# Attention on one core: three of ten units transposed by VectorE and a bounce through DRAM

### Which function is being tuned?

```python
# layer 0: 4 heads of 64
qkv = xt @ Wp.T + bp                        # xt: (B, 1024, 256)
attn = softmax(einsum('bihd,bjhd->bijh', q, k) * 64**-0.5, axis=2)
res = einsum('bijh,bjhd->bihd', attn, v).reshape(B, -1, 256) @ Wo.T + bo + xt
# layer 1: one head of 256, after a group norm over 8 groups
h = group_norm(x, norm_w, norm_b)
q, k, v = split(einsum('oc,bchw->bohw', qkv_w, h), 3)
attn = softmax(einsum('bnc,bcm->bnm', q, k) * 256**-0.5, axis=-1)
out = x + einsum('oc,bchw->bohw', proj_w, attn_times_v) + proj_b
```

### What was edited?

Three units of an image, ("H", 2, 0) and both of the second layer, take another way from the exponential to the high and low parts. ScalarE writes the exponentials with the keys regrouped; VectorE transposes the tile in place in 32x32 blocks; SyncE sends it to DRAM in four pieces and fetches it back in one, with the 32x32 blocks in their transposed places. The high part is then taken from SBUF, one slot later than before. These tiles aren't divided: the reciprocals of the sums are spread over the partitions by four transposes on TensorE per unit, copied by ScalarE, and VectorE multiplies the result of the unit by them. All low parts stay on VectorE (`POOL_LOWER` is empty). The fetched tiles lie in the first head pair's q and k tensors, or in half of `probs`.

```diff
+MOVED = (("H", 2, 0), ("L", 0, 1), ("L", 0, 0))
+POOL_LOWER = {("H", 2, 0): (), ("L", 0, 1): (), ("L", 0, 0): ()}
...
+def split_jts(slots, s):
+    here = lambda k: jts(slots, k) if slots[k]["tile"] else []
+    out = here(s) if not moved(slots[s]["tile"]) else []
+    if s and moved(slots[s - 1]["tile"]):
+        out = here(s - 1) + out
+    if s == len(slots) - 1 and moved(slots[s]["tile"]):
+        out += here(s)
+    return out
...
+            def send(tile, then_read=None):
+                u, it, _ = tile
+                sp.wait_ge(turned, at.of("turned", tile))
+                rows = bounce[stat_col(u, it)].rearrange("(b r) (q x) -> q r b x", b=4, q=4)
+                for q in range(4):
+                    if q == 3 and then_read:
+                        lower_read(sp, at, then_read)
+                    sp.dma_start(rows[q], probs[32 * q:32 * q + 32, buf(u, it), :].rearrange("p (b x) -> p b x", b=4)
+                                 ).then_inc(sent[it % 2], 16)
+            def fetch(tile):
+                u, it, _ = tile
+                sp.wait_ge(sent[it % 2], SENT * at.of(f"sent{it % 2}", tile))
+                sp.dma_start(turned_tiles(u)[:, it, :], bounce[stat_col(u, it)]).then_inc(back[u[2]], 16)
+            def turn_unit(u):
+                t = [(u, it, 0) for it in range(IT)]
+                send(t[0])
+                send(t[1], ("H", 2, 0) if u == ("L", 0, 0) and kind == BODY else None)
+                fetch(t[0])
+                send(t[2])
+                fetch(t[1])
+                send(t[3])
+                fetch(t[2])
+                fetch(t[3])
...
# TensorE
+                    if first and u in MOVED:
+                        pe.wait_ge(rden_unit, at.of("rden_unit", u))
+                        for q in range(IT):
+                            col = stat_col(u, q)
+                            last = nc.tensor.transpose(rden_bank(u)[:, q * P:(q + 1) * P],
+                                                       rden_m[:, col:col + 1].to_broadcast([P, P]), ident[:, :])
+                        last.then_inc(spread_full, 1)
...
-                if sl["tile"]:
+                if sl["tile"] and not moved(sl["tile"]):
                     transposes(s)
...
# ScalarE
+                if moved(tile):
+                    dst = dst.rearrange("p (b j r) -> p j b r", b=4, j=JT)
+                    src = src.rearrange("p (j b r) -> p j b r", b=4, j=JT)
...
+            def take_spread(u):
+                act.wait_ge(spread_full, at.of("spread_full", u))
...
+                upper(rden_all[:, :], rden_bank(u)[:, :]).then_inc(spread_taken, 1)
...
+                    if u in MOVED:
+                        act.wait_ge(back[u[2]], BACK * at.of(f"back{u[2]}", u))
+                        dst, src = dst.rearrange("p (q c) -> p q c", c=32), turned_keys(u, jt)
...
# VectorE
+            def turn(tile):
+                u, it, _ = tile
+                dve.wait_ge(exp_done, at.of("exp_done", tile))
+                block = probs[:, buf(u, it), :]
+                nc.vector.transpose(block, block).then_inc(turned, 1)
+                if it == IT - 1:
+                    cols = slice(stat_col(u, 0), stat_col(u, 0) + IT)
+                    nc.vector.reciprocal(rden_m[:, cols], den[:, cols]).then_inc(rden_unit, 1)
...
+                    if u in MOVED:
+                        nc.vector.tensor_tensor(o, acc[c][0:D, :], o, ALU.add).then_inc(part_done, 1)
+                        dve.wait_ge(part_done, at.of("part_done", (u, 0)))
+                        dve.wait_ge(spread_taken, at.of("spread_taken", u))
+                        nc.vector.tensor_tensor(o, o, rden_all[rows, :], ALU.mult).then_inc(part_done, 1)
+                        dve.wait_ge(part_done, at.of("part_done", (u, 1)))
+                        nc.vector.tensor_scalar(o, o, bias0[rows, 2, h // 2:h // 2 + 1], None,
+                                                ALU.add).then_inc(acc_done, 1)
+                        return
...
                     dve.wait_ge(pv_done, at.of("pv_done", (u, JT - 1)))
+                    dve.wait_ge(spread_taken, at.of("spread_taken", u))
                     for m in range(CC):
+                        nc.vector.tensor_tensor(acc[m][:, :], acc[m][:, :], rden_all[:, :],
+                                                ALU.mult).then_inc(part_done, 1)
+                    for m in range(CC):
+                        dve.wait_ge(part_done, at.of("part_done", (u, m)))
                         last = nc.vector.scalar_tensor_tensor(resid[:, m, cols], acc[m][:, :], vecs[:, 3, m:m + 1],
                                                               resid[:, m, cols], ALU.add, ALU.add)
...
                 for name in stage_tasks(sl, kind, n):
                     task(name)
+                tile = softmax_tile(kind, s)
+                if moved(tile):
+                    turn(tile)
...
# GpSimd
-                if tile:
+                if tile and not moved(tile):
...
                     pool.wait_ge(rden_done, at.of("rden_done", tile))
```

More of the change, by code:

```diff
@@ L159, in per_slot, with moved, by_pool @@
     return [x for s in range(len(SLOTS[kind])) for x in of(SLOTS[kind], s)]
+MOVED = (("H", 2, 0), ("L", 0, 1), ("L", 0, 0))
+POOL_LOWER = {("H", 2, 0): (), ("L", 0, 1): (), ("L", 0, 0): ()}
+def moved(tile):
+    return bool(tile) and tile[0] in MOVED
+def by_pool(u, jt):
+    return u in MOVED and jt % 2 in POOL_LOWER[u]
 def jts(slots, k):
@@ L164, in jts, with first_values, kept_tiles, moved_tiles @@
     return [(u, 2 * it), (u, 2 * it + 1)]
+def split_jts(slots, s):
[6 more added lines that the diff above has]
+    return out
+def first_values(kind):
+    slots = SLOTS[kind]
+    return [(s, slots[v]["tile"][0]) for s in range(len(slots)) for v in value_slots(slots, s)
+            if slots[v]["tile"][1] == 0]
+def kept_tiles(kind):
+    return [t for t in norm_order(kind) if not moved(t)]
+def moved_tiles(kind, parity):
+    return [t for t in softmax_order(kind) if moved(t) and t[1] % 2 == parity]
+def moved_units(kind, c):
+    return [t[0] for t in softmax_order(kind) if moved(t) and t[1] == IT - 1 and t[0][2] == c]
 def order_of(pick):
@@ L183 @@
     "ring_full": order_of(ring_order),
-    "t_full": order_of(lambda k: per_slot(k, lambda sl, s: jts(sl, s) if sl[s]["tile"] else [])),
+    "t_full": order_of(lambda k: per_slot(k, lambda sl, s: jts(sl, s) if sl[s]["tile"] and not moved(sl[s]["tile"]) else [])),
+    "thi_done": order_of(lambda k: per_slot(k, split_jts)),
+    "tlo_done": order_of(lambda k: [j for j in per_slot(k, split_jts) if not by_pool(*j)]),
+    "plo_done": order_of(lambda k: [j for j in per_slot(k, split_jts) if by_pool(*j)]),
+    "turned": order_of(lambda k: [t for t in softmax_order(k) if moved(t)]),
+    "sent0": order_of(lambda k: moved_tiles(k, 0)),
+    "sent1": order_of(lambda k: moved_tiles(k, 1)),
+    "back0": order_of(lambda k: moved_units(k, 0)),
+    "back1": order_of(lambda k: moved_units(k, 1)),
+    "part_done": order_of(lambda k: [(u, i) for u in per_slot(k, finished) if u in MOVED for i in range(2)]),
+    "spread_full": order_of(lambda k: [u for s, u in first_values(k) if u in MOVED]),
+    "spread_taken": order_of(lambda k: [u for s, u in first_values(k) if u in MOVED]),
+    "rden_unit": order_of(lambda k: [t[0] for t in softmax_order(k) if moved(t) and t[1] == IT - 1]),
     "pv_done": order_of(lambda k: per_slot(k, lambda sl, s: [j for v in value_slots(sl, s) for j in jts(sl, v)])),
@@ L187 @@
     "exp_done": order_of(softmax_order),
-    "rden_done": order_of(norm_order),
-    "norm_done": order_of(norm_order),
+    "rden_done": order_of(kept_tiles),
+    "norm_done": order_of(kept_tiles),
     "hi_done": order_of(lambda k: done_fills(k, NO_HI)),
@@ L264, in build_program @@
         chan_lo = sb("chan_lo", [P, CC, HW], F32R)
-        q_st = sb("q_st", [P, HEADS, HW], F32R)
-        k_hh = sb("k_hh", [P, HEADS, HW], F32R)
-        k_ll = sb("k_ll", [P, HEADS, HW], F32R)
+        kq = [sb(f"kq{pair}", [P, 6, HW], F32R) for pair in range(2)]
         v_st = sb("v_st", [P, HEADS, JT, 2 * D], F32R)
@@ L294, in build_program @@
         rden = sb("rden", [P, 2 * IT])
+        rden_m = sb("rden_m", [P, 2 * IT])
+        rden_all = sb("rden_all", [P, HALF])
         csum = sb("csum", [P, CC])
@@ L309, in build_program @@
         pj_t = probs[:, 5, 0:2 * C].rearrange("p (a c) -> p a c", c=C)
+        bounce = nc.dram_tensor("bounce", [2 * IT, P, HW], F32, kind="Internal").ap()
         ring = [ctx.enter_context(nc.psum_tensor(f"ring{i}", [P, HW], F32)) for i in range(2)]
@@ L322, in build_program @@
         stats_done, affine_done = S["stats_done"], S["affine_done"]
-        thi_done, tlo_done = sem("thi_done"), sem("tlo_done")
+        thi_done, tlo_done, plo_done = S["thi_done"], S["tlo_done"], S["plo_done"]
+        turned, rden_unit, part_done = S["turned"], S["rden_unit"], S["part_done"]
+        spread_full, spread_taken = S["spread_full"], S["spread_taken"]
```

(139 more changed lines are left out.)

17 lines of the change are left out of this document (9 added, 8 removed).

### Where does the old version spend its time?

One profiled execution on the slowest core, in us unless ns is written; L12 is line 12 of the kernel. 1 busy time (PEld: TensorE's weight loads), 2 busy tenths in 40 slices (PEclk: granted clock), 3 DMA queues, 4 the chain that ended last, 5 costly groups with the idle time before them and its releaser, 6 DMA issues.

```text
span 2983.0 us, 48869 instructions
## 1 busy us (share of the span) xinstructions
PE 2817.7 (94%) x15460; PEld 2365.7 (79%) x15460; DVE 2004.4 (67%) x3128; ACT 1806.7 (61%) x3146; POOL 1467.3 (49%) x825
## 2 busy tenths in 40 slices
PE   6899999999999999999999999999999999999978
PEld 5778787787887888878888877878778888788867
DVE  3776766767667576675866757676675766757653
ACT  3775665656657475665756657566575665657552
POOL 2654545554455454554545545454554545545432
PEclk9999999999999999999999999999999999999999
DMA  3220212102121011211202112021210212102000
GB/s 96 52 59 15 55 40 69 40 15 54 40 69 40 23 50 37 69 40 34 56 26 62 40 51 58 15 55 40 69 40 16 54 40 69 40 27 57 17 29 15
DMA packets 45931, 131.80 MB, mean 44 GB/s; under 512 B 8752, under 2 KB 10800, under 8 KB 45616
## 3 DMA queue, kind: packets, MB, share of 16 engines
q1 hardware_dynamic: 45616, 127.96, 16.4%
HBM read 35.66 MB, written 16.78 MB: 18 GB/s over the span
## 4 chain that ended last, share of the span: by engine, by line
issue 45%; POOL 37%; PE 13%; DVE 2%; DMA 1%; ACT 1%; POOLq 1%; SPq 1%; DVEq 0%; ACTq 0%
POOL probs L998 34%; PE ring L468 7%; PE tbank L618 2%; PE acc L468 2%; POOL chan_lo L1018 2%; POOL og_lo L1018 1%; PE acc L652 1%; PE acc L650 1%; DVE negmax L949 1%; POOLq L997 1%; DVE pt_lo L844 0%; DMA k_ll<-k_ll 0%; POOL rstd L1007 0%; DMA q_st<-o_f 0%; ACT pt_hi L689 0%
## 5 line engine op out<-in xcount | busy, mean ns | idle before, releaser
L998 POOL TENSOR_TENSOR probs<-probs,rden 128x1024 f32<-128x1024 f32 x640 | 1219.2, 1906 | 1264.0 <-DVE rden L955 1263.1
L689 ACT ACTIVATE pt_hi<-tbank 128x512 fp32r<-128x512 f32 x1280 | 699.0, 596 | 733.0 <-PE tbank L618 729.7
L844 DVE TENSOR_TENSOR pt_lo<-tbank,pt_hi 128x512 fp32r<-128x512 f32 x1280 | 819.6, 682 | 323.9 <-ACT pt_hi L689 318.4
L949 DVE TENSOR_REDUCE negmax<-ring 128x1 f32<-128x1024 f32 x640 | 778.7, 1217 | 143.9 <-PE ring L468 122.2
L697 ACT ACTIVATE probs<-ring,negmax 128x1024 f32<-128x1024 f32 x640 | 717.3, 1121 | 99.5 <-DVE negmax L949 90.6
L618 PE MATMUL tbank<-ident,probs 128*128 128x128 f32 x5120 | 682.5, 275 | 75.0 <-DVE pt_lo L844 43.8
L618 PEld LDWEIGHTS tbank<-ident,probs 128*128 128x128 f32 x5120 | 593.4, 142 | 192.7 <-DVE pt_lo L844 100.8
L468 PE MATMUL ring<-k_hh,q_st 128*128 128x512 f32 x1024 | 435.1, 425 | 37.3 <-ACT probs L697 32.6
L468 PE MATMUL ring<-k_ll,q_st 128*128 128x512 f32 x1024 | 403.6, 394 | 0.0
L652 PE MATMUL acc<-pt_lo,v_st 128*128 128x512 f32 x1024 | 402.5, 393 | 0.0
L650 PE MATMUL acc<-pt_hi,v_st 128*128 128x512 f32 x1024 | 400.5, 391 | 0.0
(11 more groups left out here) (104 smaller groups left out, 3493.6 us busy)
## 6 DMA issues: line engine op xcount, KB each, us to landing
k_hh<-k_hh SPq DMA_DIRECT2D x96, 256.0 KB, 2.9
k_ll<-k_ll SPq DMA_DIRECT2D x96, 256.0 KB, 4.3
resid<-in_x_dram SPq DMA_DIRECT2D x32, 512.0 KB, 4.2
out_dram<-resid SPq DMA_DIRECT2D x64, 256.0 KB, 2.1
x_stage<-in_x_dram SPq DMA_DIRECT2D x31, 512.0 KB, 3.3
q_st<-q_st SPq DMA_DIRECT2D x32, 256.0 KB, 3.6
q_st<-o_f SPq DMA_DIRECT2D x32, 256.0 KB, 3.8
q_st<-x_stage SPq DMA_DIRECT2D x32, 256.0 KB, 3.3
```

Source lines behind the costliest of these rows:

```text
L689: return nc.scalar.activation(dst, src, ACT.Identity, **kw)
L844: return nc.vector.tensor_tensor(dst, src, hi.bitcast(F32), ALU.subtract)
L949: nc.vector.tensor_reduce(negmax[:, b:b + 1], ring[ring_of(at, tile)][:, :], axis=AX.X, op=ALU.max, negate=True).then_inc(max_done, 1)
L998: pool.tensor_tensor(probs[:, b, :], probs[:, b, :], rden[:, b:b + 1].to_broadcast([P, HW]), ALU.mult).then_inc(norm_done, 1)
```

### How fast was the old version?

| what | value |
|---|---|
| time, median of 3 | 2989.11 us (2988.92 to 2989.76) |
| the profiled execution: its time, its span | 2984.7 us, 2983.0 us |
| TensorE busy | 2817.7 us (94%) |
| VectorE busy | 2004.4 us (67%) |
| ScalarE busy | 1806.7 us (61%) |
| GpSimd busy | 1467.3 us (49%), of it L998 1219.2 |
| transposes L618 | x5120, 682.5 us busy |
| DMA, queue of SyncE | 127.96 MB, 16.4% of 16 engines' span |
| 512 KB loads (resid), issue to landing | 4.2 us, median |
| a slot in the stretch of second-layer scores | 4.52 to 4.53 us (reductions start at 1357.44, 1361.97, 1366.50, 1371.02) |

### Did it help?

The edit cost 1.5% of the run time.

The changed kernel takes 3033.65 us (median of 4, 3032.35 to 3035.93) against 2989.02 us for the kernel before on the same chip: 1.0151 times as long, with a 95% interval of 1.0133 to 1.0168. It is 45 us or 1.5% slower, which is less than the 2% that parts "the same" from "slower" here, but far outside the scatter of the runs.

What follows compares the result with a forecast made beforehand. TensorE, busy for 94% of the span, was taken to bound the kernel. Terms of -154, +19, +40, +54 and +10 us summed to -31 us, giving 2958 us, with a range of 2885 to 3060.

Steps and rivals of the forecast that it cites:

- the one way to a slower kernel that the forecast named: Block transpose takes twice the reduction's time, VectorE sets the pace of some eleven steps per image; kernel near 3070 us.
- VectorE's step: Where the change acts: reduction, reciprocal, low parts and block transpose make 3.7 us, as long as TensorE's shortened step; slack gone.
- The transposes removed: On TensorE: eight transposes (0.80 us) go in 12 of an image's 40 steps, 192 in all: -154 us.
- four new ones per unit: On TensorE: four transposes added for each of 48 moved units, about 0.40 us each four: +19 us.
- The block transpose: On VectorE: in-place transpose of 128x1024, estimated at 1.2 us, like the reduction of as many elements.
- VectorE's new stalls: Slack gone, and (H, 2, 0)'s four turns in steps where VectorE runs back to back: 2.5 us per image, +40 us.
- The low parts: In VectorE's step: low parts counted at 1.29 us, beside 1.23 us of reduction and 0.15 of reciprocal.
- Scaling the results: Second-layer results: VectorE's 1.41 us doubles; 2 us between units, 1.4 us at image's end, 3.4 per image: +54 us.
- The bounce: Four sends, then a 512 KB fetch: some 9 us after the last turn, about what two to three steps give: +10 us.

### Why was the prediction wrong?

**The main cause.** The forecast was 31 us faster; the kernel became 45 us slower, less than 2%, an outcome to which the forecast gave 0.08 ("the same"). The measured 3034 us lies inside the stated range of 2885 to 3060 us, but that is luck: the one way to a slower kernel that the forecast named did not occur. The change takes TensorE's transposes away and hands VectorE more than it can hide, in two places. First, the low parts of the moved units read two operands from SBUF instead of one from PSUM, and VectorE then waits for GpSimd: 1.04 us on average instead of 0.68, because 91 of the 384 take 1.64 to 2.48 us. With that operand taken from PSUM again the kernel took 2990.8 us, and with the operand left in SBUF but GpSimd's instructions beside it cut short 2992.7, in place of 3033.7. Second, the block transposes of (H, 2, 0) fall into first-layer slots where VectorE had no room: with these turns cut to 32 columns, all DMA kept, the kernel took 2983.5 us. Each of the two alone is about as large as the whole slowdown of 45 us, and with both gone the kernel took 2935.8 us, 1.9% less than before the change.

**What bounds.** The forecast said that TensorE bounds the kernel, and that VectorE's step would reach TensorE's shortened one at about 3.7 us. The listed terms (1.23 + 0.15 + 1.29 + 1.2) add up to 3.87 us, not 3.7; they give 3.72 without the reciprocal, which a moved unit takes once and not once per tile. Where GpSimd was quiet, 3.7 held: two of the slots with second-layer scores went from 4.53 us to 3.71 us, with VectorE back to back. It was meant as the place where VectorE just fits, and it is where VectorE takes over.

**The transposes removed (forecast -154 us, and +19 for four new ones per unit).** The sizes were right: a unit's four new transposes, which spread its reciprocals, take 0.40 us (1228.49 to 1228.89 in the changed kernel's trace). Slots 34 to 38, which have GpSimd's work but are long on TensorE, came down from 18.83 to 15.53 us per image when the low parts came from PSUM and the turns of (H, 2, 0) and the second-layer scaling were cut short: 0.8 us per slot, as forecast. Between slots 27 and 34 only 1.6 us per image came of the 4.8 that six slots' transposes are worth, less 0.8 for the two units whose reciprocals are spread there. There VectorE runs back to back and sets the pace (read from the trace; no run isolates it), and the slot with the result of (H, 2, 0), now three dependent instructions, grew from 4.53 to 5.84 us (means of 14 images).

**The block transpose (estimated at 1.2 us, like a reduction).** It measured 1.24 us. The strongest way to the other side, a transpose of twice that, did not happen; the kernel got slower all the same.

**VectorE's new stalls (forecast 2.5 us per image, +40 us): mis-sized.** The four slots with the turns of (H, 2, 0) alone lost 3.2 us per image (17.09 to 20.31), as much as two and a half turns; with these turns cut short the kernel took 50 us less. The shortfall between slots 27 and 34 is another 2.4 us per image (4.8 - 0.8 - 1.6), some 36 us in 15 images. The forecast had 2.5 us per image for both together.

**The low parts: the step that is missing.** The forecast carried them over at their old 1.29 us per pair: the instruction, its shape and its engine stay the same. Only the place of one operand changed. That cost 43 us: the kernel took 2990.8 us with the operand from PSUM. The loss falls on the image's end: GpSimd has its low parts of the next image and its divisions for the tiles ahead there, while TensorE needs three tiles' low parts in one slot. The last two slots grew from 16.69 to 19.82 us per image where they should have shrunk, and came back to 17.58 with the operand from PSUM. The Trainium skill, "SBUF — State Buffer", section "Who interferes with whom", states that a VectorE instruction with two SBUF inputs contends with a GpSimd instruction that reads SBUF. The trace agrees: each of the 91 long subtractions ends 0.54 to 0.55 us behind the end of a GpSimd instruction, and with GpSimd's work cut short the mean fell from 1.04 to 0.69 us.

**Scaling the results (forecast +54 us): about right.** TensorE's wait between the two second-layer units is 27.0 us for 16 images, 1.7 us each, near the 2 us forecast. With the other two losses gone, cutting the second-layer products to 8 columns took 33 us off (2935.8 to 2903.1). That wait fell from 31.9 to 16.1 us only, so half of it does not come from the products. TensorE's wait for exponentials, most of it at the image's end, fell by 13.5 us (50.1 to 36.6), 0.8 us per image for the 1.4 forecast. 27 and 13.5 make some 40 us. The rest of the 33 goes with TensorE's granted clock, which was at half for 27 us of 14 images instead of 75.

**The bounce (forecast +10 us).** In the loop no wait of TensorE ends with it: ScalarE waits 54.2 us in all for fetched tiles, and slots 23 to 27 return to their old length with the bounce in place and the turns cut short. Ahead of the loop it is different: the first slot 0 begins 13.1 us later, partly behind one wait of VectorE of 4.74 us for a high part of the fetched tile and partly behind long low parts; with the low parts from PSUM it begins 6.6 us earlier (136.68). What the bounce costs in all was not isolated.

**The sum.** Forecast -31, measured +45: 76 us apart. The missing 43 for the low parts and 46 more for VectorE's stalls (50 + 36 - 40), less some 14 for the scaling, make 75. The pieces come from different runs and stretches, some of them read from one trace only, so that they come so close is partly chance.

### What carries over to other kernels?

When an operand moves from PSUM to SBUF, its instruction has to be priced again beside what GpSimd does at that time; the instruction's old duration says nothing. Work taken from a bound engine pays only in slots where the receiving engine has room, so compare the two engines slot by slot and count dependent chains at unit boundaries; an average of 67% busy hid slots that were full. Starts of one instruction that all versions share cut the span into comparable stretches and show gains and losses that cancel in the total.

### What did the hardware show that was not expected?

- VectorE and GpSimd took turns, instruction by instruction: all 91 long subtractions end 0.54 to 0.55 us behind a GpSimd instruction, a little less than one takes alone (0.69). One of them took 2.47 us, to 0.5 us past the end of the GpSimd instruction of 2.40 us that it began beside, and GpSimd's next division took 2.34 us instead of 1.90.
- Two SBUF operands by themselves cost nothing: 0.69 us at the kernel's end, where GpSimd had no work, against 0.68 us with one operand in PSUM.
- TensorE's granted clock fell to half at the image's end more often when the low parts came from PSUM (68 us in 14 images, with the turns short as well 75) than in the changed kernel (27), and took back part of what the edit had won. No run isolates why.
